# State-space stage of a two-layer model: new order of projection tiles over two PSUM banks, B turned before the products, base tiles cut in halves

### What does this kernel compute?

```python
proj = input_states @ in_proj_w.T                 # gate 8192, xBC 8192 + 2*8*128, dt 128
gate, xBC, dt = proj[..., :INTER], proj[..., INTER:INTER + CONV], proj[..., INTER + CONV:]
xBC = silu(causal_depthwise_conv(xBC, conv_w, 4 taps) + conv_b)
hs, Bm, Cm = xBC[..., :INTER], ...                # heads, B and C of each group
dt = clip(softplus(dt + dt_bias), 0); cum = cumsum(dt * A)      # per chunk
scores = (C_i . B_j) * exp(cum_i - cum_j) * mask * dt_j
y = scores @ x + (C * exp(cum)) @ state + D * hs
state = exp(cum_last) * state + (dt * exp(cum_last - cum) * x) @ B
g = y * silu(gate); g = g * rsqrt(mean_group(g * g) + eps) * norm_w
x = x + g @ out_w.T + (x @ W.T + bias + LoRA)     # "base" is x @ W.T, LoRA's first product too
```

### What was edited?

`ENTRIES` gets a new order: after B and C a gate tile stands between each two x tiles or after each pair, and "turn B" comes ahead of "products" and g3. `AT` gives the entries to the steps anew, steps 2 and 5 with two tiles, and `SILU` replaces two tables of silu moments. The turns of dt are made in two parts, four behind entry 4 and two behind entry 5, and the exponentials come at entry 2. SyncE waits for the stores of the sums at weight 7 and no longer at weight 6. In the last pass each of the five base tiles is cut by batch into two halves, one in a step, over steps 6 to 15. The next group's first turn moves to the end of step 15, and the split of the copy of B from the copy of C lets B's be made there too. The weights are laid out on the host in the new order. The diff, cut:

```diff
-ENTRIES = ["B", "C", "g0", "g1", "x0", "x1", "x2", "x3", "g2", "g3", "products", "turn B",
-           "x4", "x5", "g4", "g5", "x6", "g6", "x7", "g7"]
+ENTRIES = ["B", "C", "g0", "x0", "x1", "g1", "x2", "x3", "g2", "turn B", "products", "g3",
+           "x4", "g4", "x5", "g5", "x6", "g6", "x7", "g7"]
...
-        DT_SUM, DT_EXP, DT_TURN = 1, 3, 5
+        DT_SUM, DT_EXP, DT_TURN = 1, 2, 4
         AHEAD = 2
-        AT = [(12,), (13,), (14,), (15, 16), (17,), (18,), (19,), (20,), (21,), (22,), (23, 24),
+        AT = [(12,), (13,), (14, 15), (16,), (17,), (18, 19), (20,), (21,), (22,), (23,), (24,),
               (25,), (26,), (27,), (28,), (29, 30, 31)]
-        SILU_START = {3: (14, 12, 13), 5: (17, 16), 7: (19, 18), 10: (22, 20, 21), 13: (24, 25), 15: (28, 26, 27)}
-        SILU_END = {3: 15, 10: 23, 15: 29}
+        SILU = {0: (11,), 2: (13,), 3: (15, 12, 14), 5: (17, 16), 6: (19, 18), 9: (22, 20, 21), 12: (25, 23, 24),
+                15: (28, 26, 27)}
+        HALF_AT = 6
...
+        def at(s, last):
+            if last and s >= HALF_AT:
+                e = NE + (s - HALF_AT) // 2
+                return (e,) if (s - HALF_AT) % 2 == 0 and e - NE < NPRE else ()
+            return AT[s] if 0 <= s < NS else ()
...
@@ SyncE
-                if e == 6:
+                if e == 5:
                     sp.wait_ge(dt_dve, 5 + NTOK)
                     sp.dma_start(c.cum_dram[:, 0].rearrange("n h t -> h n t"), cum).then_inc(cum_out, 16)
...
+                if e == 7:
                     sp.wait_ge(cum_out, 48)
                     sums(0, 0)
                     sums(0, 1)
...
@@ TensorE
-                if e == DT_TURN:
+                if e in (DT_TURN, DT_TURN + 1):
                     pe.wait_ge(dt_dve, 5 + NTOK)
                     pe.wait_ge(dt_act, 4 + NTOK)
-                    for i in range(6):
+                    for i in range(4) if e == DT_TURN else range(4, 6):
                         if i >= 4:
                             pe.wait_ge(dt_copied, i - 3)
...
             def body(g, last):
                 for s in range(NS):
-                    entries = [e for e in AT[s] if made(e, last)]
-                    for e in entries[:1]:
-                        entry(g, e)
-                    if behind(g, s, 1, last):
-                        turn(*behind(g, s, 1, last))
-                    scan(g, s)
-                    for e in entries[1:]:
-                        entry(g, e)
+                    for e in at(s, last)[:1]:
+                        entry(g, e, range(1) if last and e >= NE else range(B))
+                    for e in at(s - 1, last):
+                        if last and e >= NE:
+                            entry(g, e, range(1, B))
+                    if s < NS - 1:
+                        turn(g, s + 1)
+                    scan(g, s)
+                    for e in at(s, last)[1:]:
+                        entry(g, e)
+                    if s == NS - 1 and not last:
+                        turn(g + 1, 0)
...
@@ ScalarE
                     for e in SILU.get(s, ()):
                         if e < NE or not last:
                             silu(g, e)
+                            if e == 28:
+                                copy_b(g + 1)
...
@@ VectorE
-                    for e in AT[s - 1][-1:] if s else ():
-                        if is_conv(e) and (e < NE or not last):
-                            conv(g, e)
+                    for e in single(s - 1, last):
+                        conv(g, e)
+                    if s == NS - 1 and not last:
+                        mask(g + 1)
                     if behind(g, s, 1, last):
                         scaled(*behind(g, s, 1, last))
-                    if s == NS - 1 and not last:
-                        mask(g + 1)
+                    for e in paired(s, last):
+                        conv(g, e)
```

More of the change, by code:

```diff
@@ L1013, in emit_ssm @@
         NG = 2 * CU
-        FIRST = ENTRIES.index("turn B") + 1
-        DT_SUM, DT_EXP, DT_TURN = 1, 3, 5
+        FIRST = ENTRIES.index("x4")
+        DT_SUM, DT_EXP, DT_TURN = 1, 2, 4
         AHEAD = 2
-        AT = [(12,), (13,), (14,), (15, 16), (17,), (18,), (19,), (20,), (21,), (22,), (23, 24),
+        AT = [(12,), (13,), (14, 15), (16,), (17,), (18, 19), (20,), (21,), (22,), (23,), (24,),
               (25,), (26,), (27,), (28,), (29, 30, 31)]
-        SILU_START = {3: (14, 12, 13), 5: (17, 16), 7: (19, 18), 10: (22, 20, 21), 13: (24, 25), 15: (28, 26, 27)}
-        SILU_END = {3: 15, 10: 23, 15: 29}
+        SILU = {0: (11,), 2: (13,), 3: (15, 12, 14), 5: (17, 16), 6: (19, 18), 9: (22, 20, 21), 12: (25, 23, 24),
+                15: (28, 26, 27)}
+        HALF_AT = 6
         kind = lambda e: ENTRIES[e % NE][0]
@@ L1027, in emit_ssm, with single, paired @@
         is_tile = lambda e: is_conv(e) or is_gate(e)
+        def at(s, last):
[3 more added lines that the diff above has]
+            return AT[s] if 0 <= s < NS else ()
+        def single(s, last):
+            return [e for e in at(s, last) if len(at(s, last)) == 1 and is_conv(e) and (e < NE or not last)]
+        def paired(s, last):
+            return [e for e in at(s, last)[:1] if len(at(s, last)) == 2 and is_conv(e)]
         def place(g, e):
@@ L1152, in squares_out, with base_out @@
                                  sqs[32 * b:32 * b + 1, unit, 0:L]).then_inc(var_out, 16)
+            def base_out(i):
+                sp.wait_ge(pre_done, i + 1)
+                sp.dma_start(c.pre_dram[i], pre_dst(i)).then_inc(pre_out, 16)
             for e in range(rank(FIRST, is_tile) + AHEAD + 2):
@@ L1177, in body @@
                 for s in range(NS):
-                    for e in AT[s]:
+                    if behind(g, s, 2, last):
+                        sums(*behind(g, s, 2, last))
+                    for e in at(s, last):
                         r = real(g, e, AHEAD + 2)
@@ L1181, in body @@
                             weight(r)
-                    if behind(g, s, 2, last):
-                        sums(*behind(g, s, 2, last))
                     if s == 1 and before(g, 0, 1):
@@ L1189, in body @@
                         out(*before(g, s, 1))
[L1190 to L1193, removed]
+                    if last and s >= HALF_AT + 2 and (s - HALF_AT) % 2 == 0:
+                        base_out((s - HALF_AT) // 2 - 1)
                     if s == NTOK + 1 and not last:
@@ L1208, in _ @@
             passes(sp, body)
+            base_out(NPRE - 1)
             squares_out(G - 1, 0)
@@ L1233, in slot_free, with entry @@
                     pe.wait_ge(cb_done if ENTRIES[po] == "products" else bt_done, pg + 1)
-            def entry(g, e):
+            def entry(g, e, batches=range(B)):
                 g, e = place(g, e)
-                slot_free(g, e)
+                if batches[0] == 0:
+                    slot_free(g, e)
                 if is_tile(e):
@@ L1241, in entry @@
                     q = r % feed.slots
-                    for b in range(B):
+                    for b in batches:
                         for k in range(KT):
@@ L1246, in entry @@
                                          xlo[:, k, b * L:(b + 1) * L], k == 0, k == KT - 1)
-                    mm.then_inc(tile_done, 1)
+                    if batches[-1] == B - 1:
+                        mm.then_inc(tile_done, 1)
                     return
@@ L1394, in silu, with copy_b @@
                     act.activation(tile_dst(e), slot(e), ACT.Silu).then_inc(gate_done, 1)
-            def copy_b_c(g):
+            def copy_b(g):
                 act.wait_ge(bt_turned, g + 1)
@@ L1400, in copy_b_c, with copy_c @@
                 act.activation(btok[:].rearrange("p c n -> p (c n)"), slot(e), ACT.Copy).then_inc(bt_done, 1)
+            def copy_c(g):
                 act.wait_ge(x_done, g * NCV + 2)
@@ L1445, in _ @@
                     act.activation(ecum, cum, ACT.Exp).then_inc(dt_act, 1)
+                if ENTRIES[e] == "turn B":
+                    copy_b(0)
                 if is_tile(e):
@@ L1450, in _ @@
                         first_tap(0, e)
-                    else:
+                    elif e < FIRST - 1:
                         silu(0, e)
@@ L1460, in body @@
                     if s == 0:
-                        copy_b_c(g)
-                    for e in AT[s - 1][-1:] if s else ():
-                        if last and e >= NE and made(e, last):
+                        copy_c(g)
+                    for e in single(s - 1, last):
+                        first_tap(g, e)
+                    for e in at(s - 2, last):
+                        if last and e >= NE:
                             copy_pre(e - NE)
-                        elif is_conv(e) and made(e, last):
-                            first_tap(g, e)
                     if s % NC == 0 and s % NTOK > 0 and (s > NTOK or before(g, 0, 1)):
                         copy_squares(g * 2 - 1 + s // NTOK, 1 - s // NTOK)
-                    for e in SILU_START.get(s, ()):
```

(10 more changed lines are left out.)

### What does the profiler show before the change?

How to read it: one execution, slowest core, us unless ns; L and a number is a source line. 1 busy time by engine, 2 the same in 40 slices (tenths; PEclk the granted TensorE clock), 3 DMA queues, 4 the chain that set the end, 5 groups by cost and what they waited for, 6 DMA issues and landing times. The chain is left out here.

```text
span 2263.1 us, 37073 instructions
## 1 busy us (share of the span) xinstructions
PE 2116.1 (94%) x12040; PEld 1566.3 (69%) x12040; DVE 1469.1 (65%) x1813; ACT 1374.9 (61%) x2396; POOL 885.5 (39%) x758
## 2 busy tenths in 40 slices
PE   6889999898699999999999999999999977999998
PEld 5634444476587777777777777777777755888886
DVE  4446666274468777778778687677778664555555
ACT  2145555433378888888788788788788762333222
POOL 0011111130147666667667566575766670000000
PEclk9989999998899999999999999999999997999999
DMA  4422222232335545445454455455455546444462
GB/s 132 157 79 69 77 72 62 75 125 60 93 115 174 160 154 157 151 146 164 148 163 155 126 179 158 132 159 159 140 167 158 166 165 244 142 141 141 141 213 75
DMA packets 184055, 310.81 MB, mean 137 GB/s; under 512 B 20512, under 2 KB 96800, under 8 KB 183744
## 3 DMA queue, kind: packets, MB, share of 16 engines
q1 hardware_dynamic: 183872, 308.53, 43.6%
HBM read 252.52 MB, written 55.68 MB: 136 GB/s over the span
## 5 line engine op out<-in xcount | busy, mean ns | idle before, releaser
L145 PE MATMUL ssm_pp<-xhi,ssm_lo 128*128 128x512 f32 x1192 | 482.9, 405 | 34.4 <-issue 15.2
L147 PE MATMUL ssm_pp<-xhi,ssm_hi 128*128 128x512 f32 x1192 | 469.8, 394 | 0.0
L146 PE MATMUL ssm_pp<-xlo,ssm_hi 128*128 128x512 f32 x1192 | 469.5, 394 | 0.0
L1413 ACT ACTIVATE ssm_sct<-ssm_cumb,ssm_gpar 128x128 f32<-128x128 f32 x1024 | 313.0, 390 | 57.3 <-DMA ssm_cumb<-dt_sums 49.7
L1508 DVE SCALAR_TENSOR_TENSOR ssm_xc<-ssm_pp,vectors,ssm_xc 128x1022 f32<-128x1022 f32 (+2 forms) x192 | 245.3, 1278 | 125.4 <-ACT ssm_xc L1374 110.5
L137 POOL TENSOR_TENSOR ssm_lo<-ssm_raw,ssm_hi 128x512 fp32r<-128x512 f32 x149 | 263.1, 1770 | 111.0 <-ACT ssm_hi L126 110.9
L145 PEld LDWEIGHTS ssm_pp<-xhi,ssm_lo 128*128 128x128 f32 x1192 | 226.4, 190 | 102.1 <-issue 34.3
L147 PEld LDWEIGHTS ssm_pp<-xhi,ssm_hi 128*128 128x128 f32 x1192 | 226.4, 190 | 49.0
L146 PEld LDWEIGHTS ssm_pp<-xlo,ssm_hi 128*128 128x128 f32 x1192 | 226.5, 190 | 43.7
L1543 DVE TENSOR_TENSOR ssm_sct<-ssm_sct,ssm_cbm 128x1024 f32<-128x1024 f32 x128 | 228.3, 1783 | 34.4 <-ACT ssm_sct L1420 19.2
L1674 POOL TENSOR_TENSOR ssm_go<-ssm_t,ssm_gt 128x512 f32<-128x512 f32 x128 | 164.6, 1286 | 177.0 <-DVE ssm_t L1579 112.8
(11 more groups left out here) (210 smaller groups left out, 4028.3 us busy)
## 6 DMA issues: line engine op xcount, KB each, us to landing
ssm_cumb<-dt_sums SPq DMA_DIRECT2D x96, 1024.0 KB, 6.3
ssm_raw<-w SPq DMA_DIRECT2D x149, 256.0 KB, 2.7
gated<-ssm_go SPq DMA_DIRECT2D x128, 256.0 KB, 4.9
out_graw<-gated SPq DMA_DIRECT2D x64, 512.0 KB, 4.2
out_raw<-w SPq DMA_DIRECT2D x65, 256.0 KB, 2.7
ssm_cumb<-dt_sums SPq DMA_DIRECT2D x32, 512.0 KB, 4.5
ffn_raw<-w SPq DMA_DIRECT2D x37, 256.0 KB, 2.8
stk_qs<-qk_parts SPq DMA_DIRECT2D x96, 64.0 KB, 2.2
```

Source lines behind the costliest of these rows:

```text
L145: pe.matmul(out, wlo, xhi, start=start, stop=False)
L146: pe.matmul(out, whi, xlo, start=False, stop=False)
L147: return pe.matmul(out, whi, xhi, start=False, stop=stop)
L1413: i = act.activation(sct[:, s % 2, h, :], cumb[:, s % 2, 0, h, :], ACT.Relu, scale=-1.0, bias=gpar[:, unit, 0, s % NTOK, h:h + 1])
```

### How fast was the old version?

| | |
|---|---|
| median of 3 runs | 2262.8 us (2262.0 to 2267.0) |
| the profiled execution | 2265.07 us, span 2263.1 us |
| TensorE matmul busy | 2116.1 us (94%) |
| VectorE / ScalarE / GpSimd busy | 1469.1 / 1374.9 / 885.5 us |
| 1020 to 1190 us, inside the passes | TensorE 165.39, VectorE 129.55, ScalarE 137.83, GpSimd 112.95 us busy of 170; granted clock 0.99 |
| 560 to 620 us, ahead of the passes | TensorE 42.14 us busy of 60; granted clock 0.86 |
| 1820 to 1880 us, end of the last pass | TensorE 37.61 us busy of 60; granted clock 0.80 |

### What did the forecast say?

TensorE sets the pace, busy 165.39 of 170 us in the inner passes, so only gaps can be won: 12 + 7 + 8 = 27, 2262.8 - 27 = 2236 us, range 2222 to 2252.

### Faster or slower?

New time over old: 0.9849, so faster.

The changed kernel takes 2229.1 us (median of 4 runs, 2227.6 to 2230.3); the kernel before took 2262.4 us beside it. The ratio is 0.9849, 95% interval 0.9832 to 0.9866: 33 us faster, 1.5% of the kernel.

A forecast was written before the change was run, and what follows sets the result against it.

The forecast's parts named there:

- 12 at the start: Start of the state-space stage: TensorE's 13.27 us idle before the fifth step-size turn goes, less about 1 us: minus 12.
- 7 in the inner passes: Inner passes: tiles' waits for convolutions to leave their bank, 13.6 us in 16 waits, shrink with gates between: minus 7.
- 8 in the last pass: Last pass, last five steps: half tiles fill waits of 3.38 and 2.99 us and low-clock time: minus 8.
- three cures: Stage start: two weight loads ahead of the stores' wait, exponentials one entry earlier, gate tile between fourth and fifth turn.
- the wait before the fourth tile: Start of the stage: TensorE's 4.49 us wait before the fourth tile was to stay.
- The 1 us it took off for g3: Deducted from the start's gain: g3 now waits for the copy of turned B, about 1 us.
- The way to the other side: Eight passes each 4 us longer, turn 0 delaying the first scan, silu groups bunching: 2268 us; slower 0.06.

### Why was the prediction right, and where its steps missed?

The forecast was 2236 us, 27 us faster, from 12 at the start, 7 in the inner passes and 8 in the last pass. Measured were 2229 us and 33 us: inside the range, and on the expected side. The terms were 17.0, 10.5 and 5.5 us: two forecast too small and one too large, so the sum came nearer than its terms.

**The main cause is the start of the state-space stage, 98.1 to 81.1 us.** TensorE had stood idle for 13.27 us before the fifth turn of the step sizes and ran at a lower clock behind it. With all six turns of the changed kernel put together again, ahead of the gate tile, 4.22 us of idle time and a slow stretch came back and the start took 88.4 us: 7.3 us are the gate tile between the turns. The other 9.7 us (98.1 to 88.4) belong to the new order of the first tiles and to the exponentials one entry earlier; these two were not tried apart. A part of the 9.7 is luck: the start took 93.5 us in the kernel before when only its loop was written out, as ScalarE waited 9.37 us for the late weight and not 12.88. Measured from there the start gained 12.4 us, and the part not taken apart is 5.1.

**Of the three cures that the prediction named for the start, SyncE's did not matter.** It named two weight loads moved ahead of the wait for the stores of the sums, the exponentials one entry earlier, and a gate tile between the fourth and the fifth turn, and gave no shares. The move of the loads alone, in the kernel before, gave 2260.4 us against 2264.0 beside it, ratio 0.9989. It put the loads behind the stores themselves, which wait for the exponentials, and ScalarE still stood 8.69 us for a weight. With that move alone undone in the changed kernel nothing was lost (2227.2 us): a weight was 5.27 us late, but its split stands at a gate tile, behind the first tap of x1 on which the copies of the turns depend. With the move in place the tap starts at 585.78 us, without it at 585.60. Whether the exponentials one entry earlier would have been enough in the old order of tiles, no run shows.

**The term of 12 us for the start was too small by one trace and about right by another.** Against the profiled execution of the kernel before, 17.0 us went: the 13.27 us, 2.9 us of low clock, which the prediction left out though the profile showed 0.86 granted from 560 to 620 us, and 1.0 us of the wait before the fourth tile, which it had staying at 4.49 us and which is now 3.45. The 1 us it took off for g3, waiting for the copy of turned B, did not come: only 0.24 us stood ahead of the products, and none ahead of g3. Against the other trace of the old start the gain is 12.4 us, so the nearness of the 12 says little.

**Inner passes: mechanism right, size near, one half of the story unseen.** With gates between convolutions, the tiles' waits for a bank fell from 13.6 us to 0.3, with 2.6 us new ahead of the turning of B; the forecast of 7 took about half of the 13.6, without a working. With the end of a pass put back (g3 ahead of the products and of the turning of B, the next first turn ahead of the last scan) and only the rest of the order new, the seven passes took 1083.2 us against 1092.5 before and 1082.0 with the whole change: 9.3 of the 10.5 us are that rest, chiefly gates between convolutions, as the waits for them in these passes fell from 13.3 us to 3.4 in that run. The forecast did not look at the 15.2 us in five gaps put down to issue, which are the loop's jump, and the 7.7 us of slow matmuls. The change covered the gaps all but 0.7 us with g3 and a turn, and paid 16.9 us for the scores in front of the last scan of a pass, since only 1.09 us of transposes stood there, and 7.1 us of slow matmuls behind four of these seven waits. The two nearly cancel. That one gap moved rather than went is seen only when both rows are read.

**Last pass: mechanism right, 8 us forecast, 5.5 measured.** With whole base tiles the last pass took 125.1 us against 121.0 with halves. The forecast counted both waits for weighted inputs (3.38 and 2.99 us) and the low clock as gained in full. But with the halves a wait of 3.52 us appeared in step 9 of the 16, with a state matmul pair of 1.70 us in place of 1.02 behind it, and with whole tiles it was not there.

**The way to the other side did not happen.** The prediction gave as its strongest rival 2268 us, with 4 us lost in every pass because the first turn now comes behind g3 and delays the first scan. TensorE does not wait for the first scan's inputs in any pass; a delay of this kind came at the last scan, 2.41 us.

### What carries over to other kernels?

Before a late load is moved forward, look at what its new place puts it behind, and at what stands behind it on the engine that waits. Here the new place was behind stores that waited for exponentials, and ScalarE still stood 8.69 us; with a gate tile behind the late weight, 5.27 us of lateness cost nothing. An idle stretch of TensorE cost its length and often slow matmuls behind it (about 1.6 us behind each gap of 2.5 to 3.5 us, 0 to 2.9 behind waits of 2.41), so count both. Do not take a stage's gain from one pair of traces where the same code gave 98.1 and 93.5 us. Where work is reordered to cover a gap, sum the idle time of all kinds in a whole pass, because a gap can leave one row of the waits and come back in another.

### What did the runs show of the hardware that was not expected?

The jump back of the loop was dear on TensorE with little work queued ahead of it: 2.5 to 3.5 us idle each of five times, then about 1.6 us lost to a clock that had fallen to its lower level. Written out without a loop, the kernel before took 2232.2 us against 2264.0, almost as much as the whole change brought, though its order of work was untouched; in all, a looped pass was 5.6 us longer than the same pass written out. With a 24-matmul tile and a turn ahead of the jump, TensorE had a gap of at most 0.42 us there. VectorE showed one as well (2.63 us put down to issue at 930.10 us after the change), for which TensorE did not wait.

The Trainium skill (Advanced Engine Details and Errata, section Control Flow Timing) gives a branch about 51 ns and a compare-and-branch about 108 ns. The gaps measured here, 2.5 to 3.5 us, are 23 to 33 times the longer of the two, so the measurement decides what this loop's jump costs; what else happens in the gaps, no run here shows.

The Trainium skill (the same page, section Sequencer Loop) says that the sequencer reads an engine's instructions and pushes them into a queue, where they wait for semaphores. That agrees with a jump hidden behind g3, whose last matmuls run from 925.28 us on, with the next pass's tile starting at 926.55.

A wait of the same length was not always followed by the same clock. Behind the seven waits of 2.41 us in the changed kernel the same work took 3.71 us three times and 5.0 to 6.6 us four times. Ahead of each wait TensorE had done 1.09 us of short transposes.

After the change the five stretches from one pass's first output to the next that hold a jump still take 153.8 to 157.0 us, and the one at the loop's exit, without a jump, 153.4. The five together take 9.0 us more than five times 153.4. Of this 7.1 us are the slow matmuls behind the waits for the scores, and 2.0 us lie at the jumps: from the last turn to the next tile it takes 0.54 to 1.02 us with a jump and 0.35 without. So an estimate from these rows gives the changed kernel without its loop only some 2 us at the jumps, while the wait for the scores in front of the last scan costs 24.0 us with its slow matmuls. Neither was removed in a run.
